# A fused cross-attention and sparse feed-forward layer: energies as 64-row matmuls on the two halves of TensorE's rows, softmax by batch row

### Which function is being tuned?

```python
# C = 64, N = 512, M = 128, for each of 16 batch rows
q = Wq @ up;  k = Wk @ ctx;  v = Wv @ ctx           # up = layernorm(x)
energy = einsum('bcn,bcm->bnm', q, k) / sqrt(C)
attention = softmax(energy, axis=-1)
x = x + tanh(g_xattn) * (Wskip @ up + einsum('bnm,bcm->bcn', attention, v))
# then the feed-forward layer, 1024 rows of 512, 1792 hidden of which one in each block of 32 is used
inter = xf @ c1.T @ c2.T;  idx = argmax in each block of 32
h = relu(w1[idx] . xf);  x = x + tanh(g_ffn) * (h @ w2[idx])
```

### What does the change do?

Energies of batch row b are matmuls over partitions 64b to 64b+63 alone, with 128 columns, into bank b. The two rows' matmuls alternate. The zero blocks of A are no longer read, and their memsets go. Softmax, transposes and splits work by batch row b in place of the half of the positions; both row maxima wait for the tile's last energies. xattn takes the three products of a batch row together.

```diff
         def energy(t):
...
-                for j in range(ND):
-                    js = slice(j * P, (j + 1) * P)
-                    cs = slice(j % 2 * PAIR * M, (j % 2 + 1) * PAIR * M)
-                    last = three_passes(e_ps(t, j // 2)[:, cs], up_hi(t)[:, js], up_lo(t)[:, js], A_hi(t), A_lo(t))
-                    if j % 2:
-                        last.then_inc(energy_done, 1)
+                for j in range(ND):
+                    js, cs = slice(j * P, (j + 1) * P), slice(j * M, (j + 1) * M)
+                    for n, (left, right) in enumerate(((up_hi(t), A_hi(t)), (up_hi(t), A_lo(t)), (up_lo(t), A_hi(t)))):
+                        for b in range(PAIR):
+                            last = nc.tensor.matmul(e_ps(t, b)[:, cs], left[b * C:(b + 1) * C, js], A_block(right, b),
+                                                    start=n == 0, stop=n == 2)
+                            if j == ND - 1 and n == 2:
+                                last.then_inc(energy_done, 1)
...
-            def row_max(t, half):
-                w = ND * PAIR // 2
-                dve.wait_ge(energy_done, t * 2 + half + 1)
-                nc.vector.tensor_reduce(neg_max[:, t % 2, half * w:(half + 1) * w], e_ps(t, half)[:].rearrange("p (k m) -> p k m", m=M),
+            def row_max(t, b):
+                dve.wait_ge(energy_done, t * 2 + 2)
+                nc.vector.tensor_reduce(neg_max[:, t % 2, b * ND:(b + 1) * ND], e_ps(t, b)[:].rearrange("p (j m) -> p j m", m=M),
                                         AX.X, ALU.max, negate=True).then_inc(neg_max_ready, 1)
...
             def xattn(t):
                 ps = xattn_ps(t)[:]
                 pe.wait_ge(PT_lo_ready, t * 2 + 1)
                 three_passes(ps, WT_hi[:, 1, :], WT_lo[:, 1, :], up_hi(t), up_lo(t), True, False)
-                pe.wait_ge(PT_hi_ready, t * 2 + 2)
...
                 for b in range(PAIR):
                     vs = slice(PAIR * b * C, PAIR * (b + 1) * C)
-                    nc.tensor.matmul(ps, v_hi(t)[:, vs], PT_hi(t)[:, :, b, :], start=False, stop=False)
-                    nc.tensor.matmul(ps, v_lo(t)[:, vs], PT_hi(t)[:, :, b, :], start=False, stop=False)
-                pe.wait_ge(PT_lo_ready, t * 2 + 2)
-                for b in range(PAIR):
-                    vs = slice(PAIR * b * C, PAIR * (b + 1) * C)
-                    last = nc.tensor.matmul(ps, v_hi(t)[:, vs], PT_lo(t)[:, :, b, :], start=False, stop=b == PAIR - 1)
+                    pe.wait_ge(PT_lo_ready, t * 2 + b + 1)
+                    last = three_passes(ps, v_hi(t)[:, vs], v_lo(t)[:, vs], PT_hi(t)[:, b, :], PT_lo(t)[:, b, :], False, b == PAIR - 1)
...
-            nc.gpsimd.memset(A_parts[:].bitcast(f32), 0.0).then_inc(parts_zeroed, 1)
-            nc.gpsimd.memset(A_hi(1).bitcast(f32), 0.0).then_inc(parts_zeroed, 1)
-            nc.gpsimd.memset(other[:, 2 * N + 256:4 * N].bitcast(f32), 0.0).then_inc(parts_zeroed, 1)
+            nc.gpsimd.memset(other[:, 3 * N:4 * N].bitcast(f32), 0.0).then_inc(parts_zeroed, 1)
```

More of the change, by code:

```diff
@@ L188, in probs, with e_ps @@
             flat_p = h[:].rearrange("p s w -> p (s w)") if t == 1 else probs_std[:]
-            return flat_p.rearrange("p (j b m) -> p j b m", j=ND, b=PAIR)
+            return flat_p.rearrange("p (b j m) -> p b j m", b=PAIR, j=ND)
         def PT_hi(t):
             flat_p = hT_hi[:].rearrange("p s w -> p (s w)") if t == 1 else PT_parts[:, 0, :]
-            return flat_p.rearrange("p (s b n) -> p s b n", s=2, b=PAIR)
+            return flat_p.rearrange("p (b n) -> p b n", b=PAIR)
         def PT_lo(t):
             flat_p = hT_lo[:].rearrange("p s w -> p (s w)") if t == 1 else PT_parts[:, 1, :]
-            return flat_p.rearrange("p (s b n) -> p s b n", s=2, b=PAIR)
-        def e_ps(t, half):
-            return ffn_ps[half] if t == 1 else att_ps[half]
+            return flat_p.rearrange("p (b n) -> p b n", b=PAIR)
+        def e_ps(t, b):
+            return ffn_ps[b] if t == 1 else att_ps[b]
         def AV_ps(t):
@@ L310, in flamingo_gated_layer @@
         CONSTS = 4
-        PARTS = 5
+        PARTS = 3
         def flat(ap):
@@ L454, in up_low, with normalise @@
                 nc.gpsimd.tensor_tensor(up_lo(t), up_of(t)[:], up_hi(t).bitcast(f32), ALU.subtract).then_inc(up_lo_ready, 1)
[L456 to L461, removed]
+            def normalise(t, b):
+                pool.wait_ge(inv_sum_ready, t * 2 + b + 1)
+                pr = probs(t)[:, b, :, :]
+                nc.gpsimd.tensor_tensor(pr, pr, inv_sum[:, t % 2, b * ND:(b + 1) * ND].unsqueeze(2).to_broadcast([P, ND, M]),
                                         ALU.mult).then_inc(probs_ready, 1)
@@ L667, in AV_high, with exps, PT_high @@
                 v_high(t)
-            def exps(t, half):
-                act.wait_ge(neg_max_ready, t * 2 + half + 1)
-                for jj in range(ND // 2):
-                    for b in range(PAIR):
[L673 to L677, removed]
+            def exps(t, b):
+                act.wait_ge(neg_max_ready, t * 2 + b + 1)
+                for j in range(ND):
+                    col = b * ND + j
+                    last = nc.scalar.activation(probs(t)[:, b, j, :], e_ps(t, b)[:, j * M:(j + 1) * M], ACT.Exp,
+                                                bias=neg_max[:, t % 2, col:col + 1], accum_out=row_sum[:, t % 2, col:col + 1])
                 last.then_inc(exp_ready, 1)
-            def PT_high(t, half):
-                act.wait_ge(probs_turned, t * 2 + half + 1)
-                nc.scalar.activation(flat(PT_hi(t)[:, half, :, :]), e_ps(t, half)[:], ACT.Copy).then_inc(PT_hi_ready, 1)
+            def PT_high(t, b):
+                act.wait_ge(probs_turned, t * 2 + b + 1)
+                nc.scalar.activation(PT_hi(t)[:, b, :], e_ps(t, b)[:], ACT.Copy).then_inc(PT_hi_ready, 1)
             def xfT_high(t):
@@ L953, in AV_low, with inv_sums, PT_low @@
                 nc.vector.tensor_tensor(lo, v_of(v_ps(t)[:, M:2 * M]), lo.bitcast(f32), ALU.add).then_inc(AV_lo_ready, 1)
-            def row_max(t, half):
-                w = ND * PAIR // 2
-                dve.wait_ge(energy_done, t * 2 + half + 1)
-                nc.vector.tensor_reduce(neg_max[:, t % 2, half * w:(half + 1) * w], e_ps(t, half)[:].rearrange("p (k m) -> p k m", m=M),
+            def row_max(t, b):
+                dve.wait_ge(energy_done, t * 2 + 2)
+                nc.vector.tensor_reduce(neg_max[:, t % 2, b * ND:(b + 1) * ND], e_ps(t, b)[:].rearrange("p (j m) -> p j m", m=M),
                                         AX.X, ALU.max, negate=True).then_inc(neg_max_ready, 1)
[L961 to L964, removed]
+            def inv_sums(t, b):
+                dve.wait_ge(exp_ready, t * 2 + b + 1)
+                nc.vector.reciprocal(inv_sum[:, t % 2, b * ND:(b + 1) * ND], row_sum[:, t % 2, b * ND:(b + 1) * ND]
                                      ).then_inc(inv_sum_ready, 1)
[L967 to L970, removed]
+            def PT_low(t, b):
+                dve.wait_ge(PT_hi_ready, t * 2 + b + 1)
+                nc.vector.tensor_tensor(PT_lo(t)[:, b, :], e_ps(t, b)[:], PT_hi(t)[:, b, :].bitcast(f32), ALU.subtract
+                                        ).then_inc(PT_lo_ready, 1)
             def x2_step(t):
@@ L1253, in energy, with turn_probs @@
                 for j in range(ND):
-                    js = slice(j * P, (j + 1) * P)
-                    cs = slice(j % 2 * PAIR * M, (j % 2 + 1) * PAIR * M)
-                    last = three_passes(e_ps(t, j // 2)[:, cs], up_hi(t)[:, js], up_lo(t)[:, js], A_hi(t), A_lo(t))
-                    if j % 2:
-                        last.then_inc(energy_done, 1)
-            def turn_probs(t, half):
+                    js, cs = slice(j * P, (j + 1) * P), slice(j * M, (j + 1) * M)
[5 more added lines that the diff above has]
+                                last.then_inc(energy_done, 1)
+            def turn_probs(t, b):
                 if t == 0:
                     pe.wait_ge(ident_ready, 1)
[L1263 to L1267, removed]
+                pe.wait_ge(probs_ready, t * 2 + b + 1)
+                for j in range(ND):
+                    last = nc.tensor.transpose(e_ps(t, b)[:, j * P:(j + 1) * P], probs(t)[:, b, j, :], ident[:])
                 last.then_inc(probs_turned, 1)
```

### What did one profiled run look like?

How to read it: one execution, slowest core, us unless ns; L and a number is a source line. 1 busy time by engine, 2 the same in 40 slices (tenths; PEclk the granted TensorE clock), 3 DMA queues, 4 the chain that set the end, 5 groups by cost and what they waited for, 6 DMA issues and landing times.

```text
span 240.2 us, 3909 instructions
## 1 busy us (share of the span) xinstructions
PE 227.4 (95%) x1408; PEld 197.2 (82%) x1410; DVE 168.7 (70%) x298; ACT 118.3 (49%) x336; POOL 116.3 (48%) x137
## 2 busy tenths in 40 slices
PE   6889889799999999999999999999999999999994
PEld 2666568688899889988998898989988899899883
DVE  2765877779998669898746759997737747971612
ACT  2679469966499360764683224663471221121220
POOL 4679859597859944525355040543254021230420
DMA  6999912000010100331010001311000003310002
GB/s 185 404 411 411 399 56 45 3 22 22 0 25 22 23 3 22 109 46 23 0 25 11 11 22 25 106 26 25 0 22 15 11 22 109 46 41 7 11 11 87
DMA packets 20931, 17.19 MB, mean 72 GB/s; under 512 B 16176, under 2 KB 16816, under 8 KB 20912
## 3 DMA queue, kind: packets, MB, share of 16 engines
q1 hardware_dynamic: 20480, 16.69, 21.9%
q10 hardware_dynamic: 432, 0.26, 0.4%
HBM read 11.17 MB, written 2.10 MB: 55 GB/s over the span
## 4 chain that ended last, share of the span: by engine, by line
PE 84%; DVE 7%; ACT 2%; DMA 2%; POOL 2%; issue 1%; ACTq 0%; DVEq 0%
PE ffn L335 11%; PE ffn L337 11%; PE ffn L336 11%; PE HT L336 10%; PE HT L335 10%; PE HT L337 10%; PE att L1267 3%; PE att L335 2%; PE in L1320 2%; PE att L337 2%; PE att L336 2%; DMA WT_raw<-in_WvsT 2%; PE in L1304 2%; PE att L1279 1%; PE att L1284 1%
## 5 line engine op out<-in xcount | busy, mean ns | idle before, releaser
L335 PE MATMUL HT<-xfT,w1T_hi 128*128 128x256 f32 x224 | 62.8, 280 | 0.0
L336 PE MATMUL HT<-xfT,w1T_hi 128*128 128x256 f32 x224 | 62.6, 280 | 0.0
L337 PE MATMUL HT<-xfT,w1T_lo 128*128 128x256 f32 x224 | 62.6, 279 | 0.0
L494 POOL TENSOR_TENSOR hT_lo<-h,hT_hi 128x512 fp32r<-128x512 f32 x28 | 36.2, 1294 | 47.7 <-ACT hT_hi L708 47.7
L335 PE MATMUL ffn<-w_hi,hT_hi 128*128 128x512 f32 x112 | 44.9, 401 | 0.0
L337 PE MATMUL ffn<-w_hi,hT_lo 128*128 128x512 f32 x112 | 44.2, 394 | 0.0
L336 PE MATMUL ffn<-w_lo,hT_hi 128*128 128x512 f32 x112 | 44.1, 394 | 0.0
L335 PEld LDWEIGHTS HT<-xfT,w1T_hi 128*128 128x128 f32 x224 | 42.0, 188 | 0.7 <-DVE h L1039 0.2
L336 PEld LDWEIGHTS HT<-xfT,w1T_hi 128*128 128x128 f32 x224 | 42.1, 188 | 0.6
L337 PEld LDWEIGHTS HT<-xfT,w1T_lo 128*128 128x128 f32 x224 | 42.0, 188 | 0.0
L1024 DVE TENSOR_TENSOR_SCAN first<-doubling,in 128x512 bf16<-128x512 bf16 (+1 forms) x32 | 34.7, 1085 | 0.9
(11 more groups left out here) (173 smaller groups left out, 397.7 us busy)
## 6 DMA issues: line engine op xcount, KB each, us to landing
w_raw<-in_w1T SPq DMA_DIRECT2D x7, 512.0 KB, 7.6
w_raw<-in_w SPq DMA_DIRECT2D x7, 512.0 KB, 14.1
out<-rows SPq DMA_DIRECT2D x7, 256.0 KB, 2.3
rows<-in_x SPq DMA_DIRECT2D x1, 1024.0 KB, 18.5
c_raw<-in_c2T SPq DMA_DIRECT2D x1, 640.0 KB, 8.4
rows<-in_x SPq DMA_DIRECT2D x2, 256.0 KB, 4.4
rows<-in_x SPq DMA_DIRECT2D x1, 512.0 KB, 9.6
firstT<-first SPq DMA_TRANSPOSE x32, 2.3
```

The lines of the kernel that those rows point to most:

```text
L335: nc.tensor.matmul(ps, lhs_hi, rhs_hi, start=start, stop=False)
L336: nc.tensor.matmul(ps, lhs_hi, rhs_lo, start=False, stop=False)
L337: return nc.tensor.matmul(ps, lhs_lo, rhs_hi, start=False, stop=stop)
L494: nc.gpsimd.tensor_tensor(hT_lo[:, m % 2, :], h[:, m % 2, :], hT_hi[:, m % 2, :].bitcast(f32), ALU.subtract).then_inc(hT_lo_ready, 1)
```

### How long did it take before?

| | before |
|---|---|
| median of 3 runs | 242.52 us (241.17 to 243.81) |
| profiled execution, its own time | 241.99 us |
| its span in the profile | 240.2 us |
| TensorE (PE) matmuls busy | 227.4 us, 95% |
| PE weight loads (PEld) busy | 197.2 us, 82% |
| VectorE (DVE) / ScalarE (ACT) / GpSimd (POOL) busy | 168.7 / 118.3 / 116.3 us |
| chain of waits: PE, DVE, ACT | 84%, 7%, 2% |

### Did it help?

Change in run time: +1.8%.

| | before | after |
|---|---|---|
| median of 4 runs | 243.17 us (241.17 to 244.15) | 247.03 us (246.82 to 247.49) |
| ratio | | 1.018, 95% interval 1.013 to 1.023 |
| profiled execution | 241.99 us | 246.87 us |
| its span | 240.2 us | 245.1 us |
| PE / PEld busy | 227.4 / 197.2 us | 232.0 / 198.9 us |

The kernel became slower by 3.9 us. The table has two things to see.

What follows compares the result with a forecast made beforehand. TensorE's own instruction stream was taken to set the end after the first 34 us, with VectorE and ScalarE in the chain before. 242.5 + 1.3 (later softmax) + 1.5 (pairs) = 245.3, less slack: 245.0 us, range 240.5 to 253.

Steps and rivals of the forecast that it cites:

- the overlap: In each tile's energies, the two matmuls of a pair run at once, so 12 pairs cost 1.4 us as before.
- the price of the pairs: About 0.1 us lost at each entry to and exit from the half-array stream, +1.5 us over eight tiles.
- The later softmax: Tile 0's first row maximum no longer starts after half the energies; the start slips by 1.3 us.
- the sum: Whole kernel: 242.5 + 1.3 (start) + 1.5 (pairs) = 245.3 us, less a little slack: 245.0 us.
- 12 pairs cost what 12 matmuls of 256 columns cost, nothing gained: A tile's energies: overlapping pairs at 0.12 us take 1.4 us as before; queued weight loads would make it 2.8 us.
- 0.1 us at each entry and exit, 1.5 us over eight tiles: Around each tile's energies: loss on switching to and from the half-array stream, as nothing is loaded ahead there.
- The start slips by 1.3 us, as both maxima wait: Tile 0's softmax: maxima started at 12.31 and 13.59 us; now both wait for all energies, +1.3 us.
- the predicted one over the exponentials: In the start, the chain of waits runs through neg_max and ScalarE's exponentials, carrying the 1.3 us slip.
- Later tiles have slack: Softmax of the tiles behind the start: waiting for all energies was taken to be absorbed by slack there.
- The memsets end no wait, xattn's order is neutral: Removing GpSimd's memsets ends no visible wait and xattn's new order is neutral; neither adds to the forecast.
- The pairs might cost what 128 columns alone would, 238 us: Energies: pairs at 0.06 us, 0.7 us a tile, saving 0.7 us on eight tiles less 1.3; chance of faster 0.14.

### Why the time came out as it did

The prediction was 245.0 us, slower, with a range of 240.5 to 253; measured were 247.03 against 243.17 us. The direction, the overlap and the price of the pairs were right. The later softmax was put too low, and TensorE's clock in the start wasn't in the sum. The median of 243.17 us is of four runs; 32 more of the kernel before have a median of 242.3 us, and against these the change costs 4.7 us.

**The main cause.** The larger part, 2.3 to 3.1 of the 4.7 us, is what the changed work costs at a like clock: each tile's block of pairs costs TensorE 0.24 us more than its twelve matmuls did, and the softmax begins later. With filler matmuls in the start, which took the low clock out of both kernels (mean clock 0.984 or more in all 20 runs), the change cost 244.55 against 242.26 us, 2.3 us, or 2.8 against the nine lower of the twelve times of the kernel before. With the low clock in both, 247.03 stands against 243.9 us, the median of the six runs of the kernel before with a mean clock of 0.970 or less: 3.1 us. The later maxima alone, with the energies of before, cost 1.6 to 3.1 us beside runs of a like clock, and the blocks of pairs come to 1.9 us, an estimate from 0.24 us a tile; together the two cost less than their sum.

The rest, 1.6 to 2.4 us, is the clock. In all four runs of the changed kernel the mean granted clock was 0.965 to 0.972; in the kernel before it was 0.978 or less in 16 of 32 runs, and these 16 were 1.8 us slower by the median. The change makes a cost regular that the kernel before has half the time. In the profiled execution of the changed kernel the clock was at the half level, 1.2 GHz, from 10.2 to 20.4 us, and tile 1's energies with the fillers and transposes behind them lost 2.3 us there against the profile of before, which is one of the better half. The fillers brought the clock back at 14.6 us and the time down from 247.03 to 244.55 us.

**What brings the low clock.** The fall itself is not the doing of the new matmuls. With the pairs alone in the otherwise unchanged kernel the matmuls ahead of the first energies, 8.95 us from the start, already ran at half. In a kernel that differs from before only from tile 3 on it fell at 9 us, ahead of the energies of before, and came back at 19 us. With the late maxima alone it was at half from 10 to 13 us. In each of these, as in the change, TensorE stood idle for about 1.4 us up to 8.5 to 8.8 us, and the fall came within that gap or at most 1.5 us behind it. In the profile of before the clock had not yet risen then, and came up at 13.4 us.

What differs is how long the clock stays down. In the change it did through 2.8 us of pairs, 1.0 us of fillers and a gap of 1.2 us, up to 20.4 us; with 24 matmuls of 128 columns over all 128 partitions it did past 25 us, through 5.1 us of them without a gap. The three kernels with 24 matmuls of 128 columns a tile had a mean clock of 0.972 or less in all of their twelve runs, and since one of the three uses the full array, the half array is not needed for it. In all three the softmax's head start is gone too. With the head start gone and the matmuls of before the mean clock was 0.971 in two runs of four. So the late maxima alone don't fix the low clock, and whether the form of the matmuls does, or both together, stays open: no run had the 128-column matmuls and kept the head start.

The Trainium skill, "TensorE: Matmul & The Clock Gate", section "What's actually happening", says that the engine starts at 1.2 GHz and goes to 2.4 once it has been busy, and that the point of the switch varies by about half a microsecond from run to run. That it varies agrees with the traces here, but by far more: with one and the same stream of TensorE the clock first rose at 13.4 us in the profile of before and at 5.6 us in that of the kernel that differs from tile 3 on.

**Step by step.**
- *12 pairs cost what 12 matmuls of 256 columns cost, nothing gained.* Right: 1.49 us a block against 1.43 to 1.54 at the full clock. The same 24 matmuls without the overlap took 2.63 us. The Trainium skill, "TensorEngine Tiling (Array Packing)", section "Key Properties", says that tiles can load weights and multiply in parallel; 1.49 against 2.63 us agrees.
- *0.1 us at each entry and exit, 1.5 us over eight tiles.* Right in size: 0.24 us a tile over tiles 5 to 7, which would be 1.9 us for eight, an estimate. About 0.09 us of it stand ahead of the block and 0.10 us in the first matmul behind it. The same section says that a change of tiling mode drains the engine; the two gaps fit that, and no run here separates a drain from another cause.
- *The start slips by 1.3 us, as both maxima wait.* This is the step that missed, in its size and in what it left out. The later maxima by themselves, with the energies of before, cost 1.6 to 3.1 us at a like clock, by four runs. In the change's profile the start slipped by 2.4 us (xattn of tile 0 from 19.65 to 22.02 us), and there the path was another than the predicted one over the exponentials: these began only 0.7 us later than before (13.76 against 13.04) and ended at 16.7 us, and the transposes that wait for them started at 19.6, behind tile 1's energies and fillers at half clock.
- *Later tiles have slack.* Wrong for tile 2. With the late maxima alone the distance to before grew from 0.2 to 0.9 us between tile 2's energies and the end of its xattn, as TensorE waits there for the probabilities. The later tiles had most of the slack: from tile 4's to tile 7's low-rank product the distance grew by 0.3 us.
- *The memsets end no wait, xattn's order is neutral.* Right: xattn of tile 0 took 2.20 us before and 2.22 after. In the profile the kernel after began its first products 0.83 us earlier, at 6.21 us; the kernel before with fillers, which has the memsets, began them at 6.45, so that is a difference between executions and not the memsets' doing.
- *The pairs might cost what 128 columns alone would, 238 us.* No: at 128 columns the interval of a pair was 0.124 us, not 0.06.

What the sum lacked was a term for the state in which it was read. The energies of tile 0 at 0.21 us and those of tile 1 at 0.12 us are one instruction at two clocks, and the point between them, 13.4 us, was taken as given. It was the outcome of one execution: half of the runs of the same kernel have a mean clock of 0.978 or less. That the measured time still lies within 2.0 us of the forecast owes something to the kernel before, which pays a share of that clock as well.

### What carries over to other kernels?

Where a kernel's start shows one matmul at two intervals, price the change at both and look in several runs whether the boundary stays where it is; a change can keep a block's own time and still turn a low clock that came in half of the runs into one that comes in all. Halving a matmul's columns to use two row tiles gains nothing where the smaller matmul already costs the interval of the larger one: read the intervals of such a size in the trace first. And when a kernel's times spread by more than the effect sought, one profile of it is one of several pictures: compare medians of many runs, read the clock's row of each profile, and compare runs of a like mean clock.

### What did the runs show of the hardware?

- In a row of fp32r matmuls with fresh weights each, 128-column ones start 0.11 us apart at the full clock and 0.21 us at the half level, 256-column ones 0.12 and 0.21 us. 24 of them over 128 partitions took 2.63 and 5.13 us. Over 64 partitions, by turns on the two row halves, they took 1.49 and 2.76 us.
- A row of 128-column matmuls of 5.1 us without a gap, at 1.2 GHz, didn't bring the clock up; it came past 25 us.
- TensorE's own wait on a semaphore inside the block of pairs cost 0.27 us (1.76 against 1.49 us).
- The mean granted clock of one kernel, in 32 runs, lay between 0.969 and 1.000, and its time between 241.2 and 244.6 us. Extra fillers in the idle gaps of the start kept it at 0.984 or more in 12 of 12 runs.
- The granted clock reads 1.00 in the profile of before from 0 us on, though its matmuls stand 0.21 us apart up to 13 us: the row shows a half level only behind the first recorded change, and the intervals have to be read with it.
